# An embedding, attention and expert kernel on one core: loads over 128 partitions, expert steps written out, scatters ordered by a table

## The diff under test

The expert stage gets a copy of the current expert's up weights in a ring of three buffers (`stage`), made by ScalarE. In the up products these weights are now the stationary operand and 128 slots move, so the result comes out transposed and the transposes of the activated tile fall away; the bias is added on VectorE. The last 64 of the 192 input rows are handled as two products on rows 0 to 63 and 64 to 127, for which the gathered row holds those 64 values twice. The loops are written out, with the expert's number loaded for four tiles at a time. Gathers run five ahead (two before), and results have six buffers (three before). A scatter waits for the count of landed scatters that a table gives: all those of the experts before its own, and the base rows. Empty slots fall outside the bounds of the scatter and write nothing. SyncE counts the landings. In the front, x and its weight lie over 128 partitions in 11 chunks and a remainder of 32 features; a ring of five tiles of x replaces one of three, the small loads and the embedding weights move to ScalarE's queue, and four experts' weights, not two, are queued between one tile of x and the next from the sixth tile on.

```diff
+KA = 128
+KB = H - KA
+ROW = H + KB + E
+BIAS = 2 * I + I
+STAGE = BIAS + 2 * IC
+WE = STAGE + IC * H
+RING = 5
+FIRST = (0, 2, 6, GC)
 EARLY = TILES - 2
+XG = 6
+YS = 6
+GETS = 5
+STAGES = 3
+SKIP = 4096.0
+REST = 4
...
+        stage = [x_sb[:, c * STAGE:(c + 1) * STAGE] for c in range(STAGES)]
+        lo = x_sb[:, o:o + nl // 2]
+        lo_hot = x_sb[0:TT, o:o + nl // 2].bitcast(F16).rearrange("p (c s) -> p c s", c=PAIRS)
+        glu = [lo[:, c * I:(c + 1) * I] for c in (0, 1)]
+        gs = [lo[:, (2 + c) * I:(3 + c) * I] for c in (0, 1)]
+        lin = lo[:, 4 * I:5 * I]
+        o += nl // 2
+        xT = [x_sb[:, o + c * 2 * SLOTS:o + (c + 1) * 2 * SLOTS].rearrange("p (c t) -> p c t", c=2) for c in (0, 1)]
...
+        ps_glu = [bank[n][:, 0:I] for n in (0, 1)]
+        ps_lin = [bank[n][:, 0:I] for n in (7, 2)]
+        ps_xT = bank[6][:, 0:2 * SLOTS].rearrange("p (c t) -> p c t", c=2)
+        ps_y = [bank[n][:, 0:H] for n in (3, 4)]
...
+        EXPERTS_EACH = 4
+        def expert_numbers(engine, j):
+            n = min(EXPERTS_EACH, MT - j)
+            return nc.values_load_multi_w_load_instructions(owner[0:1, j:j + n], engines=[engine],
+                                                            min_val=0, max_val=E - 1)[1]
+        x_rows = x.rearrange("i p c t -> i (p c) t")
+        x_main = x_rows[:, 0:GC * GK, :].rearrange("i (q c) t -> i q c t", c=GC)
...
+                sp.dma_start(x_ring[:, 0, c], x_main[0][:, c, :]).then_inc(s_first[n], 16)
+            each = TILES // STRIPS
+            for n in range(STRIPS):
+                sp.dma_start(xrem_sb[n * GR:(n + 1) * GR, :, :],
+                             x_rest[n * each:(n + 1) * each].rearrange("i q t -> q i t")).then_inc(s_xrem, 16)
+            def load_tile(i):
                 if i >= RING:
                     sp.wait_ge(s_emb, i - RING + 1)
-                sp.dma_start(x_ring[:, i % RING], x[i]).then_inc(s_x[i % RING], 16)
-                if i == 1:
-                    sp.dma_start(tokb_sb[:, :], tok_b.broadcast_to([TT, H])).then_inc(s_tokb, 16)
-                if i == RING - 1:
-                    sp.dma_start(vb_sb[:, :], v_b.broadcast_to([TT, H])).then_inc(s_small, 16)
-                    sp.dma_start(nscale_sb[:, :], norm_scale.broadcast_to([TT, H])).then_inc(s_small, 16)
-                    sp.dma_start(gateb_sb[:, :], gate_b.broadcast_to([TT, E])).then_inc(s_small, 16)
-                    sp.dma_start(qkb_sb[:, :], qk_b).then_inc(s_small, 16)
-                    sp.dma_start(gatew_sb[:, :, :], gate_w).then_inc(s_small, 16)
-                    sp.dma_start(b2_sb[:, :], b2).then_inc(s_small, 16)
-                    sp.dma_start(qkvw_sb[:, :, 0:3 * H + 1], qkv_w).then_inc(s_qkvw, 16)
-                    sp.dma_start(w1_sb[HK:HK + 1, :].rearrange("p (e c n) -> p e c n", e=E, c=HC)[:, :, HC - 1, :],
-                                 b1).then_inc(s_w1, 16)
-                if i >= RING:
-                    for e in range(2 * (i - RING), 2 * (i - RING) + 2):
-                        load_expert(e)
-            for e in range(2 * (TILES - RING), E):
-                load_expert(e)
+                sp.dma_start(x_ring[:, i % RING], x_main[i]).then_inc(s_x[i], 16)
+            def load_experts(e0):
+                for part in range(2):
+                    src = w1[e0:e0 + REST, KA // HC:HK, :].rearrange("e k (c q n) -> (k c) e q n", c=HC, q=2)
+                    sp.dma_start(w_blocks[part * KB:(part + 1) * KB, e0:e0 + REST, 2 * I:BIAS],
+                                 src[:, :, part, :]).then_inc(s_w, 16)
+                for e in range(e0, e0 + REST):
+                    sp.dma_start(w_blocks[:, e, 0:2 * I],
+                                 w1[e, 0:KA // HC, :].rearrange("k (c n) -> (k c) n", c=HC)).then_inc(s_w, 16)
+                    sp.dma_start(w_blocks[:, e, STAGE:WE], w2[e]).then_inc(s_w, 16)
+            for i in range(1, RING):
+                load_tile(i)
+            for i in range(RING, TILES):
+                load_experts(REST * (i - RING))
+                load_tile(i)
+            for e in range(REST * (TILES - RING), E, REST):
+                load_experts(e)
             for i in range(TILES):
                 sp.wait_ge(s_t, i + 1)
-                sp.dma_start(t_rows[i * TT:(i + 1) * TT, 0:H], hn[:, i, :]).then_inc(s_trow, 16)
-            sp.wait_ge(s_w2, 16 * E)
-            sp.dma_start(out[TOKENS:TOKENS + SLOTS, :], w2_sb[:, 0:H]).then_inc(s_base_out, 16)
+                rows = t_rows[i * TT:(i + 1) * TT, :]
+                sp.dma_start(rows[:, 0:H], hn[:, i, :]).then_inc(s_trow, 16)
+                sp.dma_start(rows[:, H:H + KB], hn[:, i, KA:H]).then_inc(s_trow, 16)
             sp.wait_ge(s_comb, 1)
-            sp.dma_start(t_rows.rearrange("(i p) n -> p i n", p=TT)[:, :, H:ROW], comb[:, :, :]).then_inc(s_trow, 16)
+            sp.dma_start(t_rows.rearrange("(i p) n -> p i n", p=TT)[:, :, H + KB:ROW],
+                         comb[:, :, :]).then_inc(s_trow, 16)
             sp.wait_ge(s_b2c, 4)
-            sp.dma_start(out[0:TOKENS, :].rearrange("(i p) n -> p i n", p=TT), h[:, :, :]).then_inc(s_base_out, 16)
-            sp.wait_ge(s_base_out, 32)
-            sp.wait_ge(s_put, 16 * MT)
+            sp.dma_start(out_rows.rearrange("(i p) n -> p i n", p=TT), h[:, :, :]).then_inc(s_base_out, 16)
+            sp.wait_ge(s_base_out, 16)
+            sp.sem_inc(s_landed, 1)
+            for j in range(MT):
+                sp.wait_ge(s_put[j % YS], 16 * (j // YS + 1))
+                sp.sem_inc(s_landed, 1)
...
-            def scatter(m, slot):
-                if m > 0:
-                    pool.wait_ge(s_put, 16 * m)
-                g.indirect_dma_start(out=out,
+                                     ).then_inc(s_got[m % XG], 16)
+            def scatter(m):
+                after = pool.value_load(owner[0:1, MT + m:MT + m + 1], min_val=1, max_val=MT + 1)
+                pool.wait_ge(s_yc, m + 1)
+                pool.wait_ge(s_landed, after)
+                g.indirect_dma_start(out=out_rows,
                                      out_offset=bass.IndirectOffsetOnAxis(ap=put_row[:, m:m + 1], axis=0),
-                                     in_=ysb[slot], in_offset=None, compute_op=ALU.add,
-                                     ).then_inc(s_put, 16)
+                                     in_=ysb[m % YS], in_offset=None, compute_op=ALU.add,
+                                     bounds_check=TOKENS - 1, oob_is_err=False,
+                                     ).then_inc(s_put[m % YS], 16)
...
             for j in range(MT):
-                if j + 2 < MT:
+                if j + GETS < MT:
                     if j > 0:
                         pool.wait_ge(s_xT, j)
-                        pool.wait_ge(s_weight, j)
-                    gather(j + 2, (j + 2) % RING)
+                        pool.wait_ge(s_yc, j)
+                    gather(j + GETS)
                 if j > 0:
-                    if j == 1:
-                        pool.wait_ge(s_table, 2)
-                        pool.wait_ge(s_base_out, 32)
-                    pool.wait_ge(s_yc, j)
-                    scatter(j - 1, (j - 1) % RING)
-            pool.wait_ge(s_yc, MT)
-            scatter(MT - 1, (MT - 1) % RING)
+                    scatter(j - 1)
+            scatter(MT - 1)
...
+                act.dma_start(tokw_sb[:, c, :], tok_main[:, c, :]).then_inc(s_first[n], 16)
+            act.dma_start(tokb_sb[:, :], tok_b.broadcast_to([TT, H])).then_inc(s_tokb, 16)
+            act.wait_ge(s_one, 1)
+            for n in range(STRIPS):
+                act.dma_start(tokw_rem[n * GR:(n + 1) * GR, n, :], tok_rest).then_inc(s_wrem, 16)
+            act.dma_start(qkvw_sb[:, :, 0:3 * H + 1], qkv_w).then_inc(s_qkvw, 16)
+            act.dma_start(qkb_sb[:, :], qk_b).then_inc(s_small, 16)
+            act.dma_start(vb_sb[:, :], v_b.broadcast_to([TT, H])).then_inc(s_small, 16)
+            act.dma_start(nscale_sb[:, :], norm_scale.broadcast_to([TT, H])).then_inc(s_small, 16)
+            act.dma_start(gateb_sb[:, :], gate_b.broadcast_to([TT, E])).then_inc(s_small, 16)
+            act.dma_start(gatew_sb[:, :, :], gate_w).then_inc(s_small, 16)
+            act.dma_start(b2_sb[:, :], b2).then_inc(s_small, 16)
+            act.dma_start(b1_sb[:, :], b1[0]).then_inc(s_b1, 16)
...
+            a.activation(fold_1[:, :], fold_1[:, :], ACT.Silu)
+            act.wait_ge(s_owner, 2)
+            act.wait_ge(s_biasc, 1)
+            act.wait_ge(s_w, 16 * N_W)
+            number = {}
+            def stage_up(j):
+                if j % EXPERTS_EACH == 0:
+                    for n, e in enumerate(expert_numbers(a.engine, j)):
+                        number[j + n] = e
+                if j >= STAGES:
+                    act.wait_ge(s_lin, j - STAGES + 1)
+                a.copy(stage[j % STAGES], w_sb[:, bass.ds(number[j] * WE, STAGE)]).then_inc(s_stage, 1)
+            def silu(j):
+                act.wait_ge(s_glu, j + 1)
```

(246 more changed lines are left out.)

161 lines of the change are left out of this document (66 added, 95 removed).

## The computation

```python
h = einsum('bnf,ef->bne', patches, W) + b                 # 960 tokens x 1440 features -> 192
h = h + attention(layernorm(h))                           # per clip, 15 x 15 scores, width 192
x = layernorm(h)
t = rmsnorm(x, norm_scale)
g = einsum('bth,eh->bte', t, gate_w) + gate_b             # 16 experts
top_vals, top_idx = top_k(g, 4); route_w = softmax(top_vals)
u = einsum('nh,ech->nec', t, mlp1_w) + mlp1_b             # 192 -> 768, even columns glu, odd lin
a = min(glu, 7) * sigmoid(1.702 * min(glu, 7)) * (clip(lin, -7, 7) + 1)
y = einsum('nec,ehc->neh', a, mlp2_w) + mlp2_b            # 384 -> 192
out = h + x + sum over the four experts of route_w * y
```

## Where the time went without the edit

| what | value |
|---|---|
| device time, median of 3 runs | 329.38 us (328.68 to 336.58) |
| span of the profiled execution (no separate time is given for it) | 333.9 us |
| PE, PEld busy | 287.1 us (86%), 217.5 us (65%) |
| DVE, ACT, POOL busy | 149.0 us, 101.0 us, 173.7 us |
| DMA moved | 32.63 MB, 98 GB/s over the span |
| DMA busy, first 96 us | 0.90 to 1.02 of 16 engines, 213 to 232 GB/s |
| DMA busy, 135 to 300 us | 0.30 to 0.32, 45 to 46 GB/s |
| chain of waits, largest entries | scatter transfers 42%, issue 12%, x transfers 8% |

### Its profile

How to read it: one execution, slowest core, us unless ns; L and a number is a source line. 1 busy time by engine, 2 the same in 40 slices (tenths; PEclk the granted TensorE clock), 3 DMA queues, 4 the chain that set the end, 5 groups by cost and what they waited for, 6 DMA issues and landing times.

```text
span 333.9 us, 5420 instructions
## 1 busy us (share of the span) xinstructions
PE 287.1 (86%) x1358; PEld 217.5 (65%) x1359; DVE 149.0 (45%) x375; ACT 101.0 (30%) x292; POOL 173.7 (52%) x200
## 2 busy tenths in 40 slices
PE   3989976879776898999998998899999999999960
PEld 2879976869654656766666665666666766666640
DVE  0111444044789335455454554454545545454520
ACT  1000212022416023343443343433343344333330
POOL 4030274053889614566565655656556666555531
PEclk9987999678955569999999999999999999999995
DMA  7999999999981141333323333323333232233321
GB/s 198 236 202 228 226 222 218 220 236 242 232 222 25 42 98 27 49 50 37 48 42 49 49 47 39 47 39 49 49 49 45 40 47 45 43 49 46 39 24 12
DMA packets 18715, 32.63 MB, mean 98 GB/s; under 512 B 3725, under 2 KB 12269, under 8 KB 18701
## 3 DMA queue, kind: packets, MB, share of 16 engines
q1 hardware_dynamic: 10061, 23.23, 30.5%
q0 software_dynamic: 8640, 9.22, 19.2%
HBM read 26.39 MB, written 6.06 MB: 97 GB/s over the span
## 4 chain that ended last, share of the span: by engine, by line
DMA 57%; PE 19%; issue 12%; DVE 5%; SPq 2%; POOL 2%; POOLq 1%; ACT 0%; DVEq 0%; ACTq 0%
DMA out<-hn_all,put_row 42%; DMA x_sb<-in_x 8%; PE bank L844 6%; DMA qkvw<-in_qkv_w 4%; PE bank L1031 4%; DMA hn_all<-t_rows,get_row 3%; PE bank L987 1%; DVE x_sb L786 1%; PE bank L853 1%; PE bank L1047 1%; PE bank L881 1%; PE bank L1019 1%; PE bank L873 1%; PE bank L921 1%; PE bank L890 1%
## 5 line engine op out<-in xcount | busy, mean ns | idle before, releaser
L1031 PE MATMUL bank<-w_sb,xT 96*128 (+1 forms) x360 | 135.5, 499 | 1.5 <-issue 0.9
L470 POOL DMA_INDIRECT out<-hn_all,put_row x45 | 71.4, 1586 | 79.3 <-ACT hn_all L584 68.9
L1031 PEld LDWEIGHTS bank<-w_sb,xT 96*128 96x128 f32 (+1 forms) x360 | 63.5, 194 | 31.0 <-issue 6.2
L462 POOL DMA_INDIRECT hn_all<-t_rows,get_row x45 | 50.3, 1119 | 16.5 <-issue 11.0
L844 PE MATMUL bank<-tokw,x_sb 120*120 120x192 f32 x192 | 46.0, 412 | 14.6 <-DMA x_sb<-in_x 14.6
L1047 PEld LDWEIGHTS bank<-w_sb,tokw 128*128 128x128 f32 x270 | 46.2, 189 | 12.7 <-issue 0.9
L844 PEld LDWEIGHTS bank<-tokw,x_sb 120*120 120x120 f32 x192 | 43.2, 242 | 15.9 <-DMA x_sb<-in_x 15.9
L1047 PE MATMUL bank<-w_sb,tokw 128*128 x270 | 51.3, 325 | 0.7 <-ACT tokw L578 0.7
L808 DVE TENSOR_SCALAR ln_all<-bank 128x384 f32<-128x384 f32 x45 | 25.1, 557 | 56.3 <-PE bank L1031 56.3
L811 DVE TENSOR_TENSOR ln_all<-ln_all 128x384 f32<-128x384 f32 x45 | 25.3, 562 | 31.3 <-ACT ln_all L595 31.3
L578 ACT COPY tokw<-bank 128x384 f32<-128x384 f32 x45 | 21.5, 478 | 54.5 <-PE bank L1040 49.8
(11 more groups left out here) (142 smaller groups left out, 233.6 us busy)
## 6 DMA issues: line engine op xcount, KB each, us to landing
w_sb<-in_w SPq DMA_DIRECT2D x16, 576.0 KB, 25.1
x_sb<-in_x SPq DMA_DIRECT2D x7, 675.0 KB, 17.1
w_sb<-in_w SPq DMA_DIRECT2D x16, 288.0 KB, 25.8
t_rows<-hn_all SPq DMA_DIRECT2D x8, 90.0 KB, 14.0
hn_all<-t_rows,get_row POOLq DMA_INDIRECT x45
out<-h SPq DMA_DIRECT2D x1, 720.0 KB, 5.3
out<-hn_all,put_row POOLq DMA_INDIRECT x45, 3.5
tokw<-in_tok_w SPq DMA_DIRECT2D x1, 540.0 KB, 6.4
```

The lines of the kernel that those rows point to most:

```text
L462: g.indirect_dma_start(out=xg[slot], out_offset=None, in_=t_rows, in_offset=bass.IndirectOffsetOnAxis(ap=get_row[:, m:m + 1], axis=0),).th ...
L470: g.indirect_dma_start(out=out, out_offset=bass.IndirectOffsetOnAxis(ap=put_row[:, m:m + 1], axis=0), in_=ysb[slot], in_offset=None, compu ...
L1031: ins = t.matmul(dst, xT[0:rows, buf, c, :], w1_sb[0:rows, bass.ds(e * W1E + (2 * c + part) * I, I)], start=(c == 0), stop=(c == HC - 1))
```

## Forecast, written ahead of the run

It took the expert stage as bound by scatter landings, TensorE almost as tight, and the front by transfers: 329.4 - 19 (stage) + 5 (front) - 4 (GpSimd steps, tail), about 311 us, lowered to 309 us by row-half overlap; range 292 to 325 us.

## Timing with the edit

The kernel after takes 284.0 us (median of 4 runs, 283.49 to 284.67) where the kernel before takes 329.53 us (4 runs, 328.68 to 336.58).

A forecast was written before the change was run, and what follows sets the result against it.

The forecast's parts named there:

- the scatter chain: Expert stage before: each scatter waits for the one before it to land, 4.56 us a step, 3.5 us of it transfer.
- The 4.1 us: Expert stage before: TensorE's work per step, two up groups, the down group and five transposes, about 4.1 us.
- the 4.56 us a step, 205 us in all: Expert stage before: time per step taken from ten steps that took 45.6 us, times 45 tiles, 205 us.
- The steps within one expert: Expert stage after: 30 steps without a landing wait, limited by GpSimd (about 3.6 us) or TensorE, put at 3.8 us each.
- The overlap of products on separate row halves: Up products on TensorE: overlapping row halves would pull the likely time from about 311 us to 309 us.
- The changes of expert: Expert stage after: up to 15 steps keep the wait for a landing, passed through SyncE, 4.8 us each.
- the tail: End of the kernel: a faster tail with empty tiles, together with fewer short GpSimd steps, gives back about 4 us.
- The front: Loads before the expert stage: bound by transfers, with 5 us lost on balance.
- the earlier start of the first tiles and the 128 partitions: Front: starting five tiles of x earlier and loading over 128 partitions may take back some 8 to 12 us.
- The queueing argument: Front: twelve experts' weights, not eight, precede the last tile of x; 3.5 MB more at 0.22 MB per us, 16 us later.
- The slower side: Whole kernel: last tile of x 16 us later and up products with 24 weight loads, TensorE 4.7 us a step; some 348 us.

## Afterwards

### Why the prediction was wrong

It forecast faster, with 309 us; the kernel took 284.0 us, 45.5 us less than before. Two of its steps failed: it added a wait of 4.8 us for each of 15 changes of expert, which TensorE never felt, and it gave the new loads only 8 to 12 us to take back, where they took back about 25 us. The main cause of the outcome is that the expert stage lost both of its limits at once. Before, a scatter's round trip (from its start to the start of the next) and TensorE's work with its waits for gathers were both about 4.3 to 4.4 us a tile. With the landings waited for one by one in the kernel after, it took 318.3 us, 34 us more; with the scatters freed in the kernel before (two thirds of them add into other tensors), but TensorE's work left, it took 330.5 us beside 330.4 us, nothing gained. Together they took the step from about 4.4 to 3.66 us, and about 35 us out of the time. The other 10 us are the front.

- **What bounded the stage before.** The prediction named the scatter chain first and TensorE at 4.1 us "almost as tight". The 4.1 us was right: 4.11 us in a step where no landing and no gather stood in the way; with the waits for gathers the mean was 4.38 us. That closeness was the useful reading, and the chain of waits alone, with 42% for the scatters, would have promised a gain that freeing them did not bring. But the 4.56 us a step, 205 us in all, came from ten steps of an execution 6 us longer than the median; at the median it was about 4.37 us, 197 us in all (an estimate). That term was some 8 us too large and made up for part of the errors below: this is luck.
- **The steps within one expert, 3.8 us.** The term was a little large: the groups on TensorE took 3.60 us. The overlap of products on separate row halves was mentioned but given only 2 us. The order that alternates the halves was worth 14 us: without it the kernel took 297.9 us and the twelve instructions 1.19 us instead of 0.87 us. (It alternates two banks of PSUM as well, which was not separated.)
- **The changes of expert, 15 at 4.8 us.** This step failed. The waits on the landed count exist (17, 16 us in all, on GpSimd), but GpSimd is busy for only 2.6 us of a 3.66 us step with its two transfers: after a scatter that came 4.1 to 4.5 us behind the one before it, others followed at 3.2 us, and TensorE never waited for it. The waits were added to the path as if nothing stood between, where six result buffers and five gathers ahead do (that it is these was not tested by a run with fewer). At 3.66 us the fifteen steps are 55 us and not 72 us. The stage took 161 us (157.4 us from the first to the last scatter and one more step), not 186 us; 4.5 us of that difference is the tail, whose last four intervals took 10.2 us in all and for which the prediction had 4 us apart.
- **The front, 5 us lost.** This step failed in sign. It put the queue at 0.22 MB per us, 16 us later for the last tile of x, and let the earlier start of the first tiles and the 128 partitions take back 8 to 12 us. That last term was the wrong one. The loads ran at 324 GB/s, and the first up product came 10.1 us earlier. With the same bytes sent to 120 + 8 and 96 + 32 partitions the rate fell to 217 GB/s at the same DMA busy share and the kernel took 308.2 us; with as many transfers over all 128 partitions it was 310 GB/s and 289.9 us. The queueing argument was right: at the old rate the embedding of the last tile of x began 17 us later than before (88.7 us against 71.5 us), 16 us were estimated, so the earlier start took back nothing. Over 128 partitions it began at 63.9 us: about 25 us taken back, some 3 us of it by the smaller number of transfers. A DMA busy share of 1.0 was read as a limit of bytes, where 1.5 times the bytes went through at the same share.
- **The slower side**, 348 us, needed the old rate and a TensorE slowed by 24 weight loads; the weight loads of the up products stayed under the products (PE had no gap in the step), and neither came about.

### What to carry to other kernels

When the largest wait in a chain is nearly as long as the work of the busiest engine, take both or expect nothing: here the scatters freed alone gained nothing, TensorE's lighter work alone some 2 us, and both together about 35 us. A wait that stays belongs in the sum only if the engine that has it has no slack and no buffers before the one that sets the pace. And before taking a load rate with DMA busy at 1.0 as fixed, look at how many partitions each transfer covers: here 128 gave 324 GB/s where loads cut at 120 and 96 gave 217 to 220 GB/s.

### What the runs showed of the hardware that was not expected

- The DMA engines show the same busy share, 1.05, at 217 GB/s and at 324 GB/s. So the busy share did not show that more bytes could be moved. The rate by partitions covered was 324 GB/s (128), 241 GB/s (64 + 64) and 217 GB/s (120 + 8 and 96 + 32).
- F32 up products of 128 columns with 128 x 128 weights start every 0.12 us (12 in 1.44 us); those on 64 rows start every 0.073 us when they alternate between the row halves (and between two banks of PSUM), and every 0.099 us in blocks of one half. In the steady step the granted clock was 1.00.
- Three clips of 128 x 128 with a bias per partition on VectorE take 0.86 to 0.87 us where the single one of 128 x 384 before took 0.56 us. It costs nothing here, since VectorE isn't the limit.
